# Two halves of 256 tokens for the sum of key squares and TensorE's key sums, in a kernel of one attention block and six local layers

### What is the reference?

```python
def l2norm(t):
    return t / jnp.maximum(jnp.linalg.norm(t, axis=-1, keepdims=True), 1e-12)

def attn_layer(x, Wqkv, qs, ksc, Wo):
    q, k, v = jnp.split(x @ Wqkv, 3, -1)            # 16 heads of 64, each: (b, h, n, 64)
    q = l2norm(q) * qs
    k = l2norm(k) * ksc
    q = q * cos * scale + rotate_half(q) * sin * scale
    k = k * cos * inv + rotate_half(k) * sin * inv
    out = local_attention(q, k, v)                   # windows of 32, each sees itself and the one before
    return out.transpose(0, 2, 1, 3).reshape(b, n, INNER) @ Wo

for i in range(6):
    x = attn_layer(shift_tokens(x), Wqkv[i], q_scale[i], k_scale[i], Wo[i]) + x
    x = ffn_layer(shift_tokens(x), ln_g[i], ln_b[i], W1[i], b1[i], W2[i], b2[i]) + x
```

### Which lines change?

GpSimd adds the two squares in two instructions of 256 tokens each. The first signals the new semaphore `sumk0_ok`, the second `sumk_ok`. TensorE waits for `sumk0_ok` and multiplies the first 256 columns, then waits for `sumk_ok` and multiplies the other 256; the second multiplication signals `sumk_mm`. The weights, the bank and what comes before and behind stay as they were. `L` is 512.

```diff
-        qfin0_ok, kfin0_ok = sem("qfin0_ok"), sem("kfin0_ok")
+        qfin0_ok, kfin0_ok, sumk0_ok = sem("qfin0_ok"), sem("kfin0_ok"), sem("sumk0_ok")
@@ TensorE, step(s), behind scores(c)
                 if quarter(n):
+                    after(pe, sumk0_ok, n)
+                    after(pe, floorq_ok, c)
+                    pe.matmul(bank_f[:, 0:L // 2], same_head[:], sumk[:, 0:L // 2], start=True, stop=True, skip_group_check=True)
                     after(pe, sumk_ok, n)
-                    after(pe, floorq_ok, c)
-                    pe.matmul(bank_f[:], same_head[:], sumk[:], start=True, stop=True).then_inc(sumk_mm, 1)
+                    pe.matmul(bank_f[:, L // 2:L], same_head[:], sumk[:, L // 2:L], start=True, stop=True,
+                              skip_group_check=True).then_inc(sumk_mm, 1)
                     after(pe, sqk_ok, n)
                     after(pe, pk_ok, n)
                     project(n, 0, q_mm)
@@ GpSimd, step(s)
                 if quarter(n):
                     after(pool, sqk_ok, n)
                     after(pool, sumk_mm, n - 1)
-                    pool.tensor_tensor(sumk[:], sq[:, 0, :], sq[:, 1, :], ALU.add).then_inc(sumk_ok, 1)
+                    pool.tensor_tensor(sumk[:, 0:L // 2], sq[:, 0, 0:L // 2], sq[:, 1, 0:L // 2], ALU.add).then_inc(sumk0_ok, 1)
+                    pool.tensor_tensor(sumk[:, L // 2:L], sq[:, 0, L // 2:L], sq[:, 1, L // 2:L], ALU.add).then_inc(sumk_ok, 1)
                     after(pool, pk_ok, n)
```

### What does the profiler show before the change?

The page is one execution under the profiler, slowest core; times in us unless marked ns, Lnnn a source line. Parts: engine busy times, 40 slices in busy tenths (PEclk is TensorE's granted clock), DMA queues, the critical chain, the costliest instruction groups (busy, mean ns, idle before and its releaser), DMA issues.

```text
span 1963.7 us, 59641 instructions
## 1 busy us (share of the span) xinstructions
PE 1802.1 (92%) x24208; PEld 998.3 (51%) x24208; DVE 1537.2 (78%) x2553; ACT 1357.7 (69%) x2863; POOL 1266.1 (64%) x1127
## 2 busy tenths in 40 slices
PE   5898999678899999999999999999999999999996
PEld 3343444345555555555555555555555555555552
DVE  4778888347887888888878888878888788888874
ACT  1454545446778778887788777887788877888771
POOL 4303110237877878787778887778778787788750
PEclk8899999878999999999999999999999999999997
DMA  8000000323433334333344323333333333333310
GB/s 178 24 2 2 2 2 2 86 47 71 99 74 71 76 73 95 91 71 71 75 87 96 77 66 80 79 88 82 73 84 79 88 72 73 85 71 72 71 44 22
DMA packets 137217, 132.63 MB, mean 68 GB/s; under 512 B 79337, under 2 KB 82985, under 8 KB 136617
## 3 DMA queue, kind: packets, MB, share of 16 engines
q1 hardware_dynamic: 136944, 128.81, 29.5%
HBM read 20.94 MB, written 1.05 MB: 11 GB/s over the span
## 4 chain that ended last, share of the span: by engine, by line
POOL 54%; issue 20%; PE 4%; DVE 1%; ACT 1%; POOLq 0%; DVEq 0%; ACTq 0%
POOL prob L1239 9%; POOL kfin L1266 6%; POOL sumk L1259 6%; POOL kfin L1263 6%; POOL kfin L1262 6%; POOL qfin L1271 6%; POOL qfin L1270 5%; POOL sumq L1280 5%; POOL kfin L1267 4%; POOL lower L1276 1%; PE bank_z L867 1%; PE bank_y L875 1%; PE bank_z L1029 1%; PE bank_a L856 1%; PE bank_z L917 0%
## 5 line engine op out<-in xcount | busy, mean ns | idle before, releaser
L1067 ACT ACTIVATE prob<-s_in,lower,rq 128x64 f32<-128x64 f32 x1536 | 535.0, 431 | 0.3
L856 PE MATMUL bank_a<-x_shift,wqk_sb 128*128 128x512 f32 x768 | 371.5, 607 | 5.9 <-ACT sq L1213 3.4
L1053 ACT ACTIVATE zT<-bank_z 128x1024 f32<-128x1024 f32 x192 | 192.8, 1018 | 78.3 <-PE bank_z L867 78.3
L856 PEld LDWEIGHTS bank_a<-x_shift,wqk_sb 128*128 128x128 f32 x768 | 147.3, 195 | 186.6 <-issue 179.6
L1239 POOL TENSOR_TENSOR prob<-prob,rden 128x1024 f32<-128x1024 f32 x96 | 182.9, 1906 | 89.9 <-DVE rden L1334 84.3
L1266 POOL TENSOR_TENSOR kfin<-rk,kfin 128x512 f32<-128x512 f32 x96 | 122.4, 1275 | 175.0 <-ACT rk L1194 116.7
L385 ACT ACTIVATE a_prob<-a_sT 128x1024 f32<-128x1024 f32 x128 | 130.6, 1024 | 103.8 <-PE a_sT L219 101.8
L494 DVE TENSOR_REDUCE a_negmax<-a_max 128x1 f32<-128x512 f32 x256 | 164.6, 685 | 47.6 <-PE a_max L169 43.7
L875 PE MATMUL bank_y<-zT,wvo_low 128*128 128x512 f32 x384 | 187.2, 610 | 0.7 <-ACT zT L1053 0.4
L875 PE MATMUL bank_y<-zT,wvo_high 128*128 128x512 f32 x384 | 187.4, 611 | 0.0
L867 PE MATMUL bank_z<-pT,xk_prev 32*128 32x128 f32 x3072 | 165.6, 284 | 10.3 <-DVE xn L1367 6.9
(11 more groups left out here) (200 smaller groups left out, 4004.0 us busy)
## 6 DMA issues: line engine op xcount, KB each, us to landing
kpad<-kfin SPq DMA_DIRECT2D x384, 128.0 KB, 2.4
qpair<-qfin SPq DMA_DIRECT2D x384, 128.0 KB, 2.4
wqk_sb<-in_wqkv SPq DMA_DIRECT2D x40, 128.0 KB, 2.7
xk_prev<-xk_own SPq DMA_DIRECT2D x24, 192.0 KB, 2.4
ffn_sb<-in_ffn SPq DMA_DIRECT2D x6, 537.5 KB, 4.4
wvo_low<-in_wqkv SPq DMA_DIRECT2D x6, 256.0 KB, 5.9
wvo_low<-in_wo SPq DMA_DIRECT2D x3, 512.0 KB, 7.0
wvo_high<-in_wqkv SPq DMA_DIRECT2D x6, 256.0 KB, 4.7
```

The lines of the kernel that those rows point to most:

```text
L856: last = pe.matmul(bank_a[:, half, :], wqk_sb[:, layer_of(u) % 2, part, half, g * P:(g + 1) * P], cols(u), start=True, stop=True)
L1053: return act.activation(out, in_, ACT.Copy)
L1067: last = act.activation(prob[:, n % 2, i, :], s_in[:, n % 2, i, :], ACT.Exp, bias=lower[:, n % 2, i:i + 1], scale=rq[:, n % 2, i:i + 1])
```

### How long did it take before?

| | |
|---|---|
| time before, median of 3 | 1958.96 us (1956.98 to 1961.83) |
| profiled execution, its own time | 1965.49 us |
| its span in the trace | 1963.7 us |
| TensorE (PE) busy | 1802.1 us, 92% |
| VectorE (DVE) busy | 1537.2 us, 78% |
| ScalarE (ACT) busy | 1357.7 us, 69% |
| GpSimd (POOL) busy | 1266.1 us, 64% |
| mean granted TensorE clock | 0.967 |
| chain that ended last | POOL 54%, issue 20%, PE 4% of the span |

### Did it help?

New time over old: 0.9916, so faster.

The changed kernel took 1944.36 us (median of 4 runs, 1939.44 to 1946.13) against 1960.06 us for the kernel before (median of 4 runs, 1956.98 to 1961.83) beside it. The ratio is 0.9916, with a 95% interval from 0.9893 to 0.9938: 15.7 us faster. The two profiled executions took 1965.49 us, above the four timed ones of the kernel before, and 1939.44 us, the lowest of the changed one, so their 26 us are not the size of the effect.

A forecast was written before the change was run, and what follows sets the result against it. The prediction took TensorE, waiting for `sumk` in 42 of 96 steps, as the bound. A gain of 8 to 12 us, partly turned into other waits, was counted as some 6 us: 1953 us, range 1944 to 1964.

The forecast's parts named there:

- What bounds: TensorE, nearly back to back through a step; its largest named wait is for `sumk`, 30.2 us in 42 of 96 steps.
- The cost on GpSimd: Two half sums of about 0.73 us, 1.46 us a pair, add 0.19 us per step, 18 us in all, mostly off the path.
- The gain in a waiting step: On TensorE, key sums end 1.94 instead of 2.23 us after GpSimd begins: 0.29 us sooner, about 0.2 us with 0.1 us allowed.
- the two discounts: On TensorE's gain: 0.1 us per step for second wait and weight load; then 8 to 12 us becomes 6 through other waits.
- 42 x 0.29 = 12 us: Upper end of the 8 to 12 us forecast over the 42 steps in which TensorE waits for `sumk`.
- The strongest way to the other side: GpSimd's cycle sets the pace; its 18 us return as later `prob` scaling and keys, about 1970 us; chance of slower 0.18.

### Why was the prediction right in its mechanism and too small in its size?

The main cause: TensorE sets the pace of the six layers, and in two of every four steps it stood waiting for GpSimd's sum of key squares. With the sum and its multiplication in halves, TensorE does the first half while GpSimd adds the second, and ends the key sums 0.28 us sooner in each of those steps. All of it comes off the step: four steps went from 61.79 to 61.24 us, 11.5 us over the kernel. The other 4 of the 15.7 us lie outside these steps, and their cause is open.

- **What bounds.** The prediction took TensorE as the tightest engine and its wait for the sum as its largest. That holds. From 587 to 1837 us the trace names three waits of TensorE in the kernel before, 27.8 us for the sum, 6.1 us for `xn` (a normalized tile from VectorE) and 4.6 us of pauses without a releaser. The 0.72 us that the prediction took for each wait is a mean of two kinds, 0.30 and 1.14 us. With 0.32 us of TensorE work added per step to the changed kernel, three of four steps grew by 0.32 to 0.33 us, and the time rose by some 25 us; in the fourth step the wait for `xn` took the addition in.
- **The cost on GpSimd.** It was put at 0.73 us for a half and 0.19 us more per step, mostly off the path. The halves took 0.728 and 0.731 us. With GpSimd's sum in two instructions and nothing else changed, the two waiting steps grew by 0.14 us and the others not at all, since the second instruction starts some 0.05 us before the first one ends. On GpSimd the path behind `rk` has room: 0.292 us more per step there left the step pattern of the changed kernel as it was.
- **The gain in a waiting step.** It was 0.29 us by the sum of durations, and "about 0.2 us" with an allowance of 0.1 us for a second wait and a second load of weights. Measured: 0.283 and 0.284 us. That the sum of durations met this so closely is partly luck, as two of its terms were off by 0.05 us each and cancel. GpSimd's pair put the end of the sum 0.14 us later where 0.19 us was expected. And from the start of the second multiplication to the query projection behind it TensorE took 0.51 to 0.54 us where 0.48 us was expected; in the steps in which the sum is already there it took 0.43 us. So the second half does take some 0.1 us longer where it is waited for, but the net gain stayed at 0.28 us and not 0.2. Without a wait between the halves (two multiplications behind one whole sum) the kernel took 0.9997 of the time before (0.9981 to 1.0012).
- **The step that failed** is the last one, the two discounts: from 0.29 to 0.2 us a step, and from 8 to 12 us down to "some 6 us". The second rested on VectorE waiting for the key sums in only 25 steps, so that `rk` comes no sooner in the rest, and on other waits taking a part. But the gain in the steps does not run through `rk`: a ScalarE copy of 0.216 us ahead of it in every step left the pattern as it was. And no other wait took a part that matters: the one for `xn` rose from 6.1 to 7.2 us. When GpSimd added only half of the sum, the waiting steps lost 0.37 and 0.55 us, and the kernel came to 0.9901 of the time before. So the steps alone gave 11.5 us, close to the undiscounted 42 x 0.29 = 12 us and twice the forecast of 6 us. Measured were 15.7 us (interval 12 to 21 us); 1944.36 us lies just inside the low end of the range of 1944 to 1964 us, and the 4 us beyond the steps are in no term of the prediction.
- **The strongest way to the other side**, GpSimd's cycle setting the pace with some 1970 us, fell with the same run of longer GpSimd work: 1948.39 us, although 28 us of work had been added. The chain that ended last runs through GpSimd for 54% of the span in the page before, and yet more work there did not change the steps.

What the pattern does not cover: from step 12 on, 21 groups of four steps give 21 x 0.55 = 11.5 us. The other 4 us of the 15.7 are not settled. Worked out in the same way, by the ratios, the six other kernels come out between 1 us faster and 5 us slower than their steps say. Among them, the two with longer GpSimd or ScalarE work ahead of the keys come out 2 and 4 us slower. So a rest of 4 us is not unusual, and a part of `rk` in it, or of the pauses described at the end, is not excluded. In the two profiles the first 12 steps were 10.7 us shorter after the change (204.8 and 194.1 us), but they also began 2.7 us later (at 382.5 and 385.3 us), and 3.3 us of the difference is one pause within the scores of the kernel before. Another part is TensorE's clock. Each of these rows shows a stretch from its start to its end, with the busy time of the engines, the granted clock and the DMA. They are the second of those 12 steps, in the kernel before and then in the changed one:

```profile
402.00:432.00 30.00, 20.43 (x231) 14.12 (x230) 11.63 (x18) 12.60 (x29) 10.10 (x9) 0.72 0.19 44
```

```profile
405.00:432.00 27.00, 17.00 (x233) 12.86 (x232) 11.55 (x18) 12.49 (x29) 10.25 (x10) 0.81 0.21 49
```

The same instructions take 3 us longer at a mean clock of 0.72 than at 0.81, that is with more of the stretch at 1.2 GHz. On the timeline of this step the projection of four passes took 3.62 us before and 1.88 us after. Over the profiles of all runs the first 12 steps took 199.7 to 204.8 us in the three kernels in which TensorE gets the sum no sooner, and 194.1 to 198.9 us in the four in which it does and TensorE has no added work. But in these four they also began later, at 384.3 to 386.5 us where it was 382.3 to 382.5 us, so up to the end of the first 12 steps the ranges overlap: 582.0 to 587.3 us in the three kernels, 579.4 to 585.4 us in the four. A share of the start in the gain is not shown: no run took the start by itself, and each profile is one execution.

The Trainium skill, "Perfetto Trace Analysis", section "Optimization Strategy", advises finding the gaps on the engine that limits, seeing which semaphore each waits for, and making that dependency start or complete sooner. The trace agrees: with the wait for the sum cut from 27.8 to 11.6 us, the steps that end behind it got 0.28 us shorter. The Trainium skill, "GPSIMD Engine Reference", section 3.1, gives about 2.6 cycles per element for an operation with two inputs at 1.2 GHz, which makes an estimate of 0.55 us for 256 elements. The trace agrees: 1.272 less 0.728 is 0.544 us.

### What carries over to other kernels?

Where one engine is busy nearly all the time and the trace names few waits on it, expect what is gained at such a wait to come off the time in full, as it came off the steps here with 0.28 us and with 0.37 and 0.55 us; discount it only by a wait that the trace shows right behind it. Splitting a producer and its consumer in halves lets them overlap: the gain per waiting step is the work that the consumer does ahead of the second half, less what the producer's second instruction adds (0.48 less 0.19 was forecast here, some 0.43 less 0.14 measured, which is 0.28 us net), and splitting either one alone gave nothing or cost time. Idle time of another engine on the same chain of data (here 1.8 us per step on GpSimd ahead of `rk`) took in the added instruction without a longer step.

### What did the runs show of the hardware beyond that?

In the runs of 128 score matmuls, which wait for no semaphore once they have begun, TensorE sometimes paused after 99 to 126 of them, for 0.2 to 3.3 us. Over the whole layers these pauses add up to 9.9 us in the profile of the kernel before and 3.9 us in that of the changed one; in the six other profiles it was 5.6 to 13.3 us. Their lengths vary between executions, but their places belong to TensorE's stream of instructions: in the changed kernel and in those with longer GpSimd or ScalarE work, whose TensorE instructions are the same, they came in the scores of quarter 14 after 111 matmuls, of quarter 20 after 121 and of quarter 31 after 122 (quarters counted from 0). The traces also show what they end with. One DMA queue carries instructions, here in the page of the kernel before (transfers, MB, share of 16 engines):

```profile
q8 instruction: 194, 3.18, 0.7%
```

All 87 pauses of the eight profiles ended 1.2 to 1.6 us after one of these transfers of 16 KB did. So TensorE seems to wait there for its next instructions. No run changed these transfers, so this cause is read from the times and not shown by an experiment.

Two neighbouring GpSimd instructions overlap a little: the two halves of 0.73 us each put the end of the sum 0.14 us later than one instruction of 1.27 us, where 0.19 us was expected from the durations alone.
